# Dividing the probabilities ahead of their transpose in four of six attentions, with the sums from ScalarE

## The chip, the cores and the metric

The kernel runs on the 8 cores of one Trainium2 chip. Each core takes 4 of the 32 batches, and the cores exchange nothing. The metric is the device time of the slowest core, in microseconds; a time is the median of several runs, and a profile is one further execution. Engine names: TensorE (PE; its weight loads PEld), VectorE (DVE), ScalarE (ACT), GpSimd (POOL), SyncE (SP, which issues the DMAs).

## The reference

Four transformer parts run one after another over x (32 x 128 x 256), each with a context of the same shape. In all there are six attentions (numbers 0 to 5) and two feed-forward parts:

```
0, 1  masked self and cross attention, 16 heads of 16, lengths; no output weights; then feed-forward (256)
2, 3  self and cross attention, 16 heads of 16, masks, output weights o2, o3;      then feed-forward (1024)
4     cross attention, 16 heads of 64, output weights o4
5     cross attention, 16 heads of 16, output weights o5
each: scores = q k^T / sqrt(dk) (+ mask);  attn = softmax(scores);  out = attn @ v;  [out @ wo + bo]
      x = layer_norm(x + out) * g + b
```

## The kernel before, in words

A core works on its four batches as four lanes; lane, attention and step make an item. A slot n is one lane in one attention. Per slot: XT turns x (two transposes), K, Q and V are projections, S makes the scores of 16 heads in four PSUM banks (a unit is a bank, four heads, 128 x 512), "max" takes each head's maximum on VectorE (L1170), "exp" runs four ACTIVATEs a unit on ScalarE with the maximum as bias (L951) and writes a buffer Pr, TP turns a unit with four transposes (L619 by way of `turn`), and an engine copies the turned unit back to a Pr buffer: ScalarE (L960) for the units with an odd number and for all of attention 4, VectorE (L1128) for the others; `turned_by` says which.

What follows differs:

- Attentions 0, 1, 2, 3, 5 (narrow). Each head's values in V16 hold 16 value columns, a column of ones and 15 of zeros, so that PV (16 products, L782) yields the context and the sum of the probabilities, 32 rows a head, in one bank. ScalarE copies that to OT (512 columns, L968). E1 turns it back with four transposes, and VectorE takes the reciprocal of the sums (L1190) and multiplies (L1206 or L1202). In attentions 2, 3 and 5 step E2 then turns the divided context again (two transposes), ScalarE copies it to OnT (L975), and E3 multiplies by the output weights. In attentions 0 and 1 GpSimd adds it to x instead.
- Attention 4 (wide). VectorE sums each unit's probabilities (L1177) and takes the reciprocal (L1183), GpSimd multiplies the unit by it in place (L1371, "scale"), and TP waits for that; PVW, two copies to OT and E3 follow.

Behind E3 come the addition of x and LayerNorm: statistics and two products on VectorE (L1250 to xc, L1259 to X), and the inverse root on GpSimd (L1341, L1345). GpSimd also adds bias rows to X (L1364) and spreads keys (L1294).

The order of items on each engine is written out: `PLACES` gives for every engine, attention and step the place of each of the four lanes in one common numbering, and `make_orders` sorts by it. Each engine runs its list in order. `place_banks` and `place_probabilities` derive from the same numbers which of 8 PSUM banks and 14 Pr buffers an item takes, and whom it waits for. Semaphores count: `tile_full` (TensorE), `tile_act` and `tile_dve` (evictions), `probs` (exp), `maxima`.

The DMAs all go out from SP in one list: constants C (L557), x of lane 0, w_k and w_q of attention 0, x of lane 1, w_v, x of lanes 2 and 3 and so on. ScalarE converts the identity and the causal mask from C ahead of its loop (L857, L859); its first eviction is XT of lane 0 (L871).

## Time and profile before

| what | value |
|---|---|
| median of 3 runs | 325.48 us (325.38 to 326.11) |
| the profiled execution's own time | 326.89 us |
| its span on the slowest core (core 0) | 325.0 us |
| spans of the other cores | 321.4 to 323.1 us |
| mean granted TensorE clock of core 0 | 0.996 |
| instructions | 8437 |
| DMA | 17.47 MB in 11240 packets |

The span runs from the first to the last instruction of a core; what lies around it (1.9 us here) belongs to the execution's own time. Matmuls overlap in the pipeline, so a matmul's own duration is longer than the distance to the next, and busy TensorE is no measure of how much it could do; the chain of waits shows the distances. A group of a line gives busy time, mean duration in ns of one instruction, and the idle time ahead of them with what ended it.

### The profile page before, as it was taken

The numbers are of one execution on the slowest core, as the hardware profiler recorded it, in microseconds if no ns is written. First come the engines' busy times: TensorE is split into PE (matmuls) and PEld (weight loads), VectorE is DVE, ScalarE is ACT, GpSimd is POOL, SyncE is SP. The second block draws the span as 40 slices with busy tenths as digits, with TensorE's granted clock in tenths as the row PEclk, the third lists the DMA queues.
The fourth block names the chain that finished last, engine by engine and source line by source line (L and its number), as shares of the span: only waits on it lengthen the run. The fifth ranks groups of instructions, "written<-read, shape, count | busy, mean of one in ns | idle before, by whom it ended". The sixth has DMA issues, their size and how long they took to land.

```text
span 325.0 us, 8437 instructions; the slowest of 8 cores (321.4 to 325.0 us)
## 1 busy us (share of the span) xinstructions
PE 309.3 (95%) x3108; PEld 261.9 (81%) x3108; DVE 206.3 (63%) x468; ACT 209.1 (64%) x667; POOL 100.7 (31%) x159
## 2 busy tenths in 40 slices
PE   1899999999999999999999999999999999999992
PEld 1787888888786898889788899998799888788871
DVE  3264998787867767856688345372435728357776
ACT  2256677867674897658778823683178737189970
POOL 1110335433736423224035125062205505131022
PEclk9999999999999999999999999999999999999998
DMA  6999991000000004000030000000000000000001
GB/s 131 303 327 298 314 311 53 2 8 31 0 2 2 1 3 131 0 2 1 2 132 2 3 0 2 0 2 0 4 1 2 2 0 2 2 1 3 2 2 65
DMA packets 11240, 17.47 MB, mean 54 GB/s; under 512 B 832, under 2 KB 9792, under 8 KB 11072
## 3 DMA queue, kind: packets, MB, share of 16 engines
q1 hardware_dynamic: 11200, 16.94, 16.7%
q8 instruction: 25, 0.41, 0.6%
q14 instruction: 15, 0.12, 0.1%
HBM read 16.41 MB, written 0.52 MB: 52 GB/s over the span
## 4 chain that ended last, share of the span: by engine, by line
PE 87%; DVE 4%; ACT 3%; DMA 3%; issue 1%; POOL 0%; SPq 0%; POOLq 0%; DVEq 0%; ACTq 0%
PE bank L614 49%; PE bank L619 18%; PE bank L756 6%; PE bank L782 6%; ACT Pr L951 3%; DMA W<-w_q 3%; PE bank L731 3%; PE bank L806 2%; DVE nmax L1170 2%; PE bank L751 2%; PE bank L769 1%; DVE Pr L1128 0%; POOL rstd L1341 0%; DVE stats L1240 0%; POOLq L399 0%
## 5 line engine op out<-in xcount | busy, mean ns | idle before, releaser
L951 ACT ACTIVATE Pr<-bank,nmax 128x128 f32<-128x128 f32 x384 | 106.8, 414 | 26.6 <-DVE nmax L1170 26.2
L1170 DVE TENSOR_REDUCE nmax<-bank 128x4 f32<-128x512 f32 x96 | 61.1, 683 | 29.7 <-PE bank L731 11.2
L614 PE MATMUL bank<-XT,W 128*128 128x128 f32 x512 | 66.6, 282 | 3.9 <-DMA W<-w_k 2.7
L614 PEld LDWEIGHTS bank<-XT,W 128*128 128x128 f32 x512 | 63.0, 196 | 8.2 <-issue 6.1
L619 PE MATMUL bank<-C,Pr 128*128 128x128 f32 x384 | 53.7, 275 | 1.1 <-ACT Pr L951 0.8
L619 PEld LDWEIGHTS bank<-C,Pr 128*128 128x128 f32 x384 | 43.3, 141 | 6.7 <-ACT Pr L951 2.6
L960 ACT ACTIVATE Pr<-bank 128x512 f32<-128x512 f32 x56 | 34.6, 653 | 12.6 <-PE bank L619 12.6
L1341 POOL TENSOR_SCALAR rstd<-mv 128x1 f32<-128x1 f32 x32 | 15.5, 485 | 64.8 <-DVE mv L1245 64.8
L1128 DVE COPY Pr<-bank 128x512 f32<-128x512 f32 x40 | 27.3, 687 | 10.3 <-PE bank L619 10.0
L1364 POOL TENSOR_TENSOR X<-X,RV 128x256 f32<-128x256 f32 x20 | 14.5, 728 | 47.9 <-PE bank L619 47.9
L1371 POOL TENSOR_TENSOR Pr<-Pr,wrec 128x512 f32<-128x512 f32 x16 | 16.3, 1039 | 33.2 <-DVE wrec L1183 33.1
L614 PE MATMUL bank<-CT,W 128*128 128x128 f32 x192 | 24.4, 277 | 0.0
L871 ACT ACTIVATE XT<-bank 128x256 f32<-128x256 f32 x32 | 13.1, 414 | 17.3 <-PE bank L619 17.1
L614 PE MATMUL bank<-W,CT 128*128 128x512 f32 (+1 forms) x64 | 23.3, 491 | 0.0
L614 PEld LDWEIGHTS bank<-CT,W 128*128 128x128 f32 x192 | 22.7, 192 | 0.5 <-ACT Pr L960 0.2
L968 ACT ACTIVATE OT<-bank 128x512 f32<-128x512 f32 x28 | 17.9, 639 | 7.9 <-PE bank L782 6.1
L756 PE MATMUL bank<-K,Q 32*128 32x256 f32 x320 | 22.9, 400 | 0.0
L782 PE MATMUL bank<-Pr,V 128*32 128x128 f32 x640 | 21.6, 276 | 0.0
L782 PEld LDWEIGHTS bank<-Pr,V 128*32 128x32 f32 x640 | 16.3, 110 | 4.6 <-issue 3.3
L756 PEld LDWEIGHTS bank<-K,Q 32*128 32x128 f32 x320 | 14.6, 184 | 6.4 <-issue 5.2
L1294 POOL TENSOR_TENSOR K<-K,parity 128x512 f32<-128x512 f32 x12 | 12.5, 1040 | 23.0 <-ACT K L901 15.2
L986 ACT ACTIVATE H<-bank,CB 128x128 f32<-128x128 f32 x40 | 11.8, 381 | 11.9 <-PE bank L614 11.8
(117 smaller groups left out, 471.0 us busy)
## 6 DMA issues: line engine op xcount, KB each, us to landing
RV<-row_vec SPq DMA_DIRECT2D x1, 2304.0 KB, 15.7
W<-w_k SPq DMA_DIRECT2D x5, 256.0 KB, 9.4
W<-w_q SPq DMA_DIRECT2D x5, 256.0 KB, 9.8
W<-w_v SPq DMA_DIRECT2D x5, 256.0 KB, 9.1
W<-w_f SPq DMA_DIRECT2D x1, 1024.0 KB, 8.7
W<-w_g SPq DMA_DIRECT2D x1, 1024.0 KB, 14.0
W<-w_k SPq DMA_DIRECT2D x1, 1024.0 KB, 16.1
W<-w_v SPq DMA_DIRECT2D x1, 1024.0 KB, 16.1
```

The lines of the kernel that those rows point to most:

```text
L614: last = pe.matmul(dst, a, b, start=(k == 0), stop=(k == len(lhsTs) - 1))
L619: last = pe.transpose(dst[:, i * P:(i + 1) * P], src[:, i * P:(i + 1) * P], ident)
L756: last = pe.matmul(scores_of(u)[:, 2 * c * P:2 * (c + 1) * P], q[rows, c * P:(c + 1) * P], k2[rows, c, :, :], start=(square is None and c ...
L782: last = pe.matmul(tile_of(it)[32 * t:32 * t + 32, b * P:(b + 1) * P], on_ring(V16, "value", n)[:, h, :], p[:, at:at + P], start=True, sto ...
L951: last = act.activation(p[:, i * P:(i + 1) * P], scores_of(u)[:, i * P:(i + 1) * P], ACT.Exp, bias=nm[:, i:i + 1])
L960: act.activation(p[:, :], tile_of(it)[:, :], ACT.Copy).then_inc(tile_act, 1)
L968: act.activation(o[:, :], tile_of(it)[:, :], ACT.Copy).then_inc(tile_act, 1)
L1128: dve.tensor_copy(p[:, :], tile_of(it)[:, :]).then_inc(tile_dve, 1)
L1170: dve.tensor_reduce(on_ring(nmax, "max", u)[:, :], scores_of(u)[:, :].rearrange("p (h t) -> p h t", t=P), AX_X, ALU.max, negate=True).then ...
L1341: pool.tensor_scalar(r[:, :], on_ring(mv, "norm", key)[:, 1:2], EPS, None, ALU.add).then_inc(eps_done, 1)
L1364: pool.tensor_tensor(X_b[:, :], X_b[:, :], g0_seen[:, :] if name == "g0" else row(name), ALU.add).then_inc(added, 1)
L1371: pool.tensor_tensor(p, p, on_ring(wrec, "wide", u)[:, :].unsqueeze(2).to_broadcast([P, UH, P]), ALU.mult).then_inc(wide_norm, 1)
```

## The change

In attentions 2, 3 and 5 the probabilities are divided by their sums ahead of TP, as attention 4 did already, and in all four attentions with output weights the sums come from the exponentials' accumulator output (`accum_out`) instead of a reduce. VectorE keeps the reciprocal (now `psum` to `prec`), GpSimd the product. Values lie in V2: a head's 32 columns hold its 16 value columns in the first or second half and zeros elsewhere, so that two heads' products add up in the same 32 rows, and PV gives the context in 256 columns, already turned as E3 needs it. OT, E1 and E2 go from these attentions; ScalarE copies PV to OnT. All turned units are now copied by ScalarE. V16 and V2 are rings of two (V16 was a ring of three), OnT becomes a ring of two. The constants come in two DMAs with a semaphore each. `PLACES` is new throughout.

```diff
-        {"K 1": (269, 787, 853, 898), "K 0": (306, 757, 824, 890), "V 0": (324, 803, 876, 931),
+        {"K 1": (202, 816, 934, 952), "K 0": (240, 733, 846, 900), "V 1": (307, 806, 946, 989),
...
-def turned_by(u):
-    return "ACT" if wide(u // UNITS) or u % 2 else "DVE"
...
-        V16 = ring(3, "V16_", [P, HEADS, 32])
+        V16, V2 = ring(2, "V16_", [P, HEADS, 32]), ring(2, "V2_", [P, HEADS, 32])
...
-        wsum, wrec = ring(4, "wsum", [P, UH]), ring(4, "wrec", [P, UH])
+        psum, prec = ring(4, "psum", [P, UH]), ring(4, "prec", [P, UH])
...
+        def own_columns(v):
+
+
+            return v[:, :, :].rearrange("p (i s) (q d) -> p i (s q) d", s=2, d=DK)[:, :, 0::3, :]
...
-            sp.dma_start(C[:, :], consts[:, :]).then_inc(consts_in, 16)
+            sp.dma_start(C[:, 0:P], consts[:, 0:P]).then_inc(ident_in, 16)
             load_x(0)
             load_weight("k0")
             load_weight("q0")
-            load_x(1)
+            sp.dma_start(C[:, P:C_COLS], consts[:, P:C_COLS]).then_inc(consts_in, 16)
             load_weight("v0")
-            for b in range(2, LANES):
+            for b in range(1, LANES):
                 load_x(b)
...
+                    for c in range(KC):
+                        for parity_of in range(2):
+                            for t in range(4):
+                                h = HU * c + 2 * t + parity_of
+                                u = UNITS * n + t
+                                p, at = Pr[P_HOME[("turned", u)]], heads_of(u).index(h) * P
+                                last = pe.matmul(tile_of(it)[32 * t:32 * t + 32, c * P:(c + 1) * P],
+                                                 on_ring(V2, "value2", n)[:, h, :], p[:, at:at + P],
+                                                 start=(parity_of == 0), stop=(parity_of == 1), skip_group_check=True)
...
-                    if wide(u // UNITS):
-                        pe.wait_ge(wide_norm, done("scale", u))
+                    if att(u // UNITS) in NO_OUT_WEIGHT:
+                        pe.wait_ge(probs, done("exp", u))
                     else:
-                        pe.wait_ge(probs, done("exp", u))
+                        pe.wait_ge(p_scaled, done("scale", u))
...
-                elif kind == "E2":
-
-                    n = it[1]
-                    evicted(("E1", n))
-                    turn(tile_of(it), on_ring(O, "e1", n), KC).then_inc(tile_full, 1)
...
-                        evicted(("E2", n))
-                        parts = split(on_ring(OnT, "e2", n), KC)
+                        evicted(("PV", n))
+                        parts = split(on_ring(OnT, "narrow_pv", n), KC)
...
+            act.wait_ge(ident_in, 16)
+            act.activation(ident_b[:, :], ident, ACT.Copy)
             act.wait_ge(consts_in, 16)
-            act.activation(ident_b[:, :], ident, ACT.Copy)
             at = C_AT["causal"]
...
+                        j = AT["summed"][u]
+                        if j >= len(psum):
+                            act.wait_ge(p_inverted, done("sums", INDEX["summed"][j - len(psum)]))
+                        for i in range(UH):
+                            last = act.activation(p[:, i * P:(i + 1) * P], scores_of(u)[:, i * P:(i + 1) * P], ACT.Exp,
+                                                  bias=nm[:, i:i + 1], accum_out=on_ring(psum, "summed", u)[:, i:i + 1])
                     last.then_inc(probs, 1)
...
-                    dve.tensor_reduce(on_ring(wsum, "wide", u)[:, :],
-                                      Pr[P_HOME[("exp", u)]][:, :].rearrange("p (h t) -> p h t", t=P), AX_X,
-                                      ALU.add).then_inc(wide_sum, 1)
-                    dve.wait_ge(wide_sum, done("wide", u))
-                    if i >= len(wrec):
-                        dve.wait_ge(wide_norm, done("scale", INDEX["wide"][i - len(wrec)]))
-                    dve.reciprocal(on_ring(wrec, "wide", u)[:, :], on_ring(wsum, "wide", u)[:, :]).then_inc(wide_rec, 1)
+                    if i >= len(prec):
+                        dve.wait_ge(p_scaled, done("scale", INDEX["sums"][i - len(prec)]))
+                    dve.reciprocal(on_ring(prec, "sums", u)[:, :], on_ring(psum, "summed", u)[:, :]).then_inc(p_inverted, 1)
```

Three places in the order of instructions follow, before and now. First, SP's queue at the start of the program (C the constants, W a weight, RV and CB bias rows and columns). Before:

```order
L557 DMA C<-consts 128x396
L547 DMA X<-x 128x256
L552 DMA W<-w_k 128x2x256
L552 DMA W<-w_q 128x2x256
L547 DMA X<-x 128x256
L552 DMA W<-w_v 128x2x256
L547 DMA X<-x 128x256 x2
```

and now:

```order
L569 DMA C<-consts 128x128
L559 DMA X<-x 128x256
L564 DMA W<-w_k 128x2x256
L564 DMA W<-w_q 128x2x256
L573 DMA C<-consts 128x268
L564 DMA W<-w_v 128x2x256
L559 DMA X<-x 128x256 x3
```

The greater part of the constants, with the causal mask, has moved behind w_q, and x of lane 1 behind w_v.

Second, TensorE at the end of the program, in attention 5 (C,Pr are transposes of TP, Pr,V is PV, C,OT is E1, C,O is E2, W,OnT is E3). Before:

```order
L619 MATMUL bank<-C,OT 128x128 x4
L782 MATMUL bank<-Pr,V_1 32x128 x16
L619 MATMUL bank<-C,O 128x128 x2
L619 MATMUL bank<-C,OT 128x128 x4
L614 MATMUL bank<-W,OnT 128x256 x2
L619 MATMUL bank<-C,O 128x128 x2
L614 MATMUL bank<-W,OnT 128x256 x2
```

and now:

```order
L806 MATMUL bank<-Pr,V_0 32x128 x16
L631 MATMUL bank<-C,Pr 128x128 x4
L626 MATMUL bank<-W,OnT 128x256 x4
L631 MATMUL bank<-C,Pr 128x128 x12
L806 MATMUL bank<-Pr,V_1 32x128 x16
L626 MATMUL bank<-W,OnT 128x256 x2
```

E1 and E2 are gone; between the last PV and the last E3 no other matmul is left, and three units of TP stand right ahead of that PV.

Third, ScalarE at the same place, with buffer numbers (Pr<-bank,nmax is exp; Pr<-bank alone the copy of a turned unit). Before:

```order
L951 ACTIVATE Pr10<-bank1,nmax4 128x128 x4
L951 ACTIVATE Pr12<-bank5,nmax5 128x128 x4
L968 ACTIVATE OT1<-bank0 128x512
L951 ACTIVATE Pr11<-bank3,nmax6 128x128 x4
L951 ACTIVATE Pr5<-bank6,nmax7 128x128 x4
L960 ACTIVATE Pr6<-bank4 128x512
L975 ACTIVATE OnT0<-bank0 128x256
L968 ACTIVATE OT0<-bank2 128x512
L960 ACTIVATE Pr9<-bank7 128x512
L968 ACTIVATE OT1<-bank4 128x512
```

and now:

```order
L979 ACTIVATE Pr0,psum0<-bank1,nmax4 128x128 x4
L979 ACTIVATE Pr2,psum1<-bank5,nmax5 128x128 x4
L979 ACTIVATE Pr10,psum2<-bank3,nmax6 128x128 x4
L1003 ACTIVATE OnT1<-bank6 128x256
L1003 ACTIVATE OnT0<-bank1 128x256
L979 ACTIVATE Pr3,psum3<-bank0,nmax7 128x128 x4
L988 ACTIVATE Pr11<-bank5 128x512
L988 ACTIVATE Pr5<-bank3 128x512
L988 ACTIVATE Pr1<-bank4 128x512
L988 ACTIVATE Pr6<-bank6 128x512
```

Each exponential now writes a column of psum as well, the OT copies are gone, and all four turned units of the last lane are copied here, one behind another.

## Rows read from the trace of the kernel before

**Rows 1.** The page, part 1: busy time of each engine, share of the span, instructions.

```profile
PE 309.3 (95%) x3108; PEld 261.9 (81%) x3108; DVE 206.3 (63%) x468; ACT 209.1 (64%) x667; POOL 100.7 (31%) x159
```

**Rows 2.** Windows: stretch, length, busy us of PE, PEld, DVE, ACT, POOL, clock.

```profile
15.00:120.00 105.00, 103.58 (x1083) 85.71 (x1083) 78.62 (x188) 75.39 (x248) 39.60 (x64) 1.00 0.33 108
120.00:325.00 205.00, 198.82 (x2003) 170.32 (x2001) 123.22 (x263) 130.37 (x414) 58.77 (x83) 0.99 0.05 14
```

**Rows 3.** The chain that ended last, by line: 15 to 42 us, then 120 to 200 us.

```profile
by line: ACT Pr L951 20.0%; DVE nmax L1170 13.7%; PE bank L614 13.0%; PE bank L756 8.0%; issue 7.0%; PE bank L751 6.8%; PE bank L619 5.1%; DVE Pr L1128 4.4%; PE bank L782 3.7%; DVE K L1057 2.2%; PE bank L769 2.2%; POOL rstd L1345 2.1%; POOL
...
by line: PE bank L614 56.6%; PE bank L619 23.4%; PE bank L782 8.9%; PE bank L756 8.1%; PE bank L751 2.2%; PE bank L769 1.1%
```

**Rows 4.** The same chain in order of time: start us, length us, what (two pieces).

```profile
46.27 0.87 PE bank L619 x8
...
299.70 1.01 PE bank L782 x32
```

**Rows 5.** Groups by line: busy us, mean ns of one, idle before and its releaser.

```profile
L951 ACT ACTIVATE Pr<-bank,nmax 128x128 f32<-128x128 f32 x384 | 106.8, 414 | 26.6 <-DVE nmax L1170 26.2
...
L960 ACT ACTIVATE Pr<-bank 128x512 f32<-128x512 f32 x56 | 34.6, 653 | 12.6 <-PE bank L619 12.6
L1128 DVE COPY Pr<-bank 128x512 f32<-128x512 f32 x40 | 27.3, 687 | 10.3 <-PE bank L619 10.0
...
L968 ACT ACTIVATE OT<-bank 128x512 f32<-128x512 f32 x28 | 17.9, 639 | 7.9 <-PE bank L782 6.1 <-PE bank L806 1.7
...
L1371 POOL TENSOR_TENSOR Pr<-Pr,wrec 128x512 f32<-128x512 f32 x16 | 16.3, 1039 | 33.2 <-DVE wrec L1183 33.1
...
L1177 DVE TENSOR_REDUCE wsum<-Pr 128x4 f32<-128x512 f32 x16 | 10.8, 672 | 1.6 <-ACT Pr L951 1.4
...
L975 ACT ACTIVATE OnT<-bank 128x256 f32<-128x256 f32 x12 | 4.9, 408 | 3.6 <-PE bank L619 3.6
L619 PE MATMUL bank<-C,O 128*128 128x128 f32 x24 | 4.8, 282 | 0.0
...
L1183 DVE RECIPROCAL wrec<-wsum 128x4 f32<-128x4 f32 x16 | 2.9, 178 | 0.6
```

**Rows 6.** Timeline of ScalarE: start us, length us, what, with its count.

```profile
15.03 0.68 ACT L871 ACTIVATE XT<-bank 128x256 f32<-128x256 f32 x2
...
20.53 4.23 ACT L951 ACTIVATE Pr<-bank,nmax 128x128 f32<-128x128 f32 x16 [2.58 <-DVE nmax L1170]
```

**Rows 7.** Tile ne, VectorE's accumulator read: duration in ns min/median/max.

```profile
L1154 DVE DVE_READ_ACCUMULATOR ne<-bank x8: 78/82/84, 16.0 to 82.5; 128x1 f32 x8
```

**Rows 8.** Timeline of the start, 0 to 22 us: mask, XT, first products.

```profile
3.48 0.29 ACT L859 ACTIVATE causal_b<-C 128x128 bf16<-128x128 f32 x1
...
4.86 0.38 ACT L871 ACTIVATE XT<-bank 128x256 f32<-128x256 f32 x1 [1.09 <-PE bank L619]
...
7.53 2.05 PE L614 MATMUL bank<-XT,W 128*128 128x128 f32 x8 [2.71 <-DMA W<-w_k]
...
10.78 2.08 PE L614 MATMUL bank<-XT,W 128*128 128x128 f32 x8 [1.21 <-DMA W<-w_q]
11.11 0.42 DVE L1012 TENSOR_REDUCE absmax<-X 128x1 f32<-128x256 f32 x1 [6.34 <-DMA X<-x]
...
12.65 1.92 PE L614 MATMUL bank<-W,XT 128*128 128x256 f32 x4
...
21.03 1.05 PE L614 MATMUL bank<-XT,W 128*128 128x128 f32 x8
```

**Rows 9.** Timeline, 216 us, a division and LayerNorm; then tile xc, all its instructions.

```profile
216.22 1.04 POOL L1371 TENSOR_TENSOR Pr<-Pr,wrec 128x512 f32<-128x512 f32 x1 [0.15 <-DVE wrec L1183]
...
216.70 0.83 DVE L1250 SCALAR_TENSOR_TENSOR xc<-Y,mv,RV 128x256 f32<-128x256 f32 x1
...
L1250 DVE SCALAR_TENSOR_TENSOR xc<-Y,mv,RV x32: 483/485/835, 35.4 to 320.9; 128x256 f32<-128x256 f32 x32
```

**Rows 10.** The chain in order of time, 312 to 325 us (two pieces).

```profile
315.61 0.61 ACT OT L968
...
318.64 1.15 PE bank L614 x4
```

More of the change, by code:

```diff
@@ L181 @@
     "DVE": (
[25 rows of a table removed]
-         "LN att": (1070, 1047, 1082, 1086), "LN end att": (1078, 1056, 1088, 1089)},
-        {"start steps": 0, "start scales": 28, "wide bias v4": 32, "BT ln1b": 101, "BT lnfb": 103, "BC f0": 112,
-         "start masks": 113, "BV v2": 149, "BC q2": 156, "BC k2": 264, "BV o4": 531},
[12 rows of a table added]
+         "LN end att": (482, 572, 587, 621)},
[14 rows of a table added]
+        {"start steps": 0, "start scales": 27, "wide bias v4": 31, "BT lnfb": 61, "BT ln1b": 71, "start masks": 88,
+         "BC f0": 93, "BC q2": 106, "BV v2": 124, "BC k2": 140, "BV o4": 507},
@@ L329 @@
     "batch": list(range(BATCH)),
-    "wide": [it[1] for it in pick("DVE", {"sums"})],
+    "sums": [it[1] for it in pick("DVE", {"sums"})],
     "scale": [it[1] for it in pick("POOL", {"scale"})],
@@ L998, in _ @@
             dve.memset(minus_b[:, :], -BIG)
-            for i in range(len(V16)):
-                dve.memset(V16[i][:, :, DK:DK + 1], 1.0)
-                last = dve.memset(V16[i][:, :, DK + 1:32], 0.0)
+            for v in V16:
+                dve.memset(v[:, :, DK:DK + 1], 1.0)
+                dve.memset(v[:, :, DK + 1:32], 0.0)
+            for v in V2:
+                last = dve.memset(v[:, :, :], 0.0)
             last.then_inc(constants_done, 1)
```

139 lines of the change are left out of this document (71 added, 68 removed), and 166 rows, old and new, of the table PLACES.

## The prediction

> **What bounds the kernel now.** I read the page's busy times first, then the stages by windows, then the chain of waits, and only then single groups. TensorE is the fullest engine: 309.3 us of the 325.0 us span, with ScalarE (209.1) and VectorE (206.3) near two thirds and GpSimd at 31% [rows 1]. By stage, ScalarE has 75.4 us in the 105 us from 15 to 120 and VectorE 78.6; from 120 to the end they have 130.4 and 123.2 of 205 [rows 2]. The chain tells where that slack matters. From 120 to 200 us it is nothing but matmul lines: TensorE alone sets the pace, and an instruction taken off it there is time won. From 15 to 42 us it is otherwise: the exponentials hold 20.0% of the chain, the maxima 13.7% [rows 3]. So the kernel has three parts: a start that waits for weights, a first attention limited by the hand-over between VectorE and ScalarE, and some 190 us limited by TensorE, with a tail of single steps behind.
>
> **TensorE's saving.** In attentions 2, 3 and 5 (12 slots) the four transposes of E1 and the two of E2 go: 72 instructions, the 24 of E2 being one group [rows 5]. Eight transposes take 0.87 us in the chain, 0.109 each [rows 4], so 72 × 0.109 = 7.8 us. The value products stay 16 a slot; half of them now add onto what the other half wrote. Before, their 32 instructions take 1.01 us [rows 4]; the count and the four column groups are unchanged, so I price that at nothing. Bounds: 0 and another 1.01 us a slot (12 us), if adding forbade all overlap; I take 0, as the projections too add one chunk onto another in the same columns. All of this lies where the chain is pure TensorE: **-7.8 us**.
>
> **ScalarE's load.** It takes over the 40 turned tiles that VectorE copied: 40 × 0.62 (34.6 / 56) = 24.7 us. It loses 12 evictions E2 (4.9 us), and 12 PV evictions shrink from 512 to 256 columns: 12 × (0.64 - 0.41) = 2.8 us [rows 5]. New is the sum: 64 units × 4 = 256 exponentials that also write an accumulator. No row shows that on ScalarE. On VectorE it is an instruction of its own, 82 ns [rows 7]. Bounded by rows: below, 0 (the read hides in the exponential's own end). Above, the read waits until an exponential has ended: sixteen in a row take 4.23 us, so they start every (4.23 - 0.41) / 15 = 0.255 us although each lasts 0.41 [rows 5, 6]; ended ones plus a read would come every 0.49, +0.24 each, 61 us in all. I take 0.08, 20.5 us, which is VectorE's row and close to ScalarE's own fixed part: two XT copies of 256 columns start 0.30 apart, and 256 columns are 0.21 of that (0.62 - 0.41 for 256 more), so some 0.09 is fixed [rows 5, 6]. ScalarE then has 209.1 + 24.7 - 7.7 + 20.5 = 246.6 us. After 120 us: 130.4 + 14.8 (24 copies) - 7.7 + 20.5 = 158 of 197, 80% instead of 64%. From 15 to 120: 75.4 + 16 × 0.62 = 85.3 of 105, while VectorE falls to 78.6 - 16 × 0.68 = 67.7. There the chain held 5.4 us of exponentials and 3.7 of maxima [rows 3]; one grows by a seventh, the other shrinks by as much, +0.2. After 120 us I put one group of four with its reads (1.1 + 0.3 = 1.4 us) on TensorE's path, since tiles now have one evictor that also holds the exponentials. Together **+1.6 us**, bounds -1 and what case C gives.
>
> The Trainium skill, "ScalarE: Activation LUTs", section on what the table load costs, says that back-to-back ACTIVATEs overlap by about 93 ns. Here it is 0.41 - 0.255 = 0.155 us, and the measurement decides. If the read undid just the page's overlap and added its own 0.08, the estimate would be 256 × 0.17 = 44 us of ScalarE.
>
> **VectorE and GpSimd.** VectorE also drops 16 reduces (10.8 us) and gains 48 reciprocals of 0.18; it has slack. GpSimd gets 48 divisions of 1.04 us [rows 5], 50 us: 58.8 + 50 = 109 of 197 after 120 us, 55%. A unit now goes reciprocal, division, transpose: 1.22 us more ahead of TP, while behind PV the steps OT, E1, divide, E2 go. With four lanes interleaved I count both as covered by other lanes' TensorE work. If that cover fails, case D applies. In GpSimd's queue behind a waiting division stand additions to X and rstd of other lanes; in VectorE's, behind a reciprocal, maxima; in ScalarE's, behind an exponential that waits for its sum's buffer (ring of 4), evictions.
>
> **The start.** SP now sends 128 columns of the constants first and the other 268 behind w_q, where X of lane 1 stood. ScalarE converts the causal mask ahead of its loop, so it waits for that second piece, and the first XT eviction stands behind it. The piece lands no sooner than w_q, which released Q at 10.78, and about when X of lane 1 did, 11.11 [rows 8]. Mask and XT copy (0.29 + 0.38) put the first K product near 11.5 instead of 7.53; K and Q at 2.05 and 2.08 put V near 15.6 instead of 12.65: +2.9. The early matmuls run at half pace: eight in 2.05 us against 1.05 at 21.03 [rows 8]. What stood from 12.65 to 15.1 (8 instructions, 2.5 us) should by then run at full pace, 1.3 to 1.4, which gives back 1.1: **+1.8 us**, between 0 and 2.9. X arriving later and the two cleared V2 buffers lie under that.
>
> **The tail.** Today PV's end to E3 of the last lane is 315.61 to 318.64, 3.0 us [rows 10]; one OnT copy (0.41) replaces it, -2.6. Added are reciprocal and division (1.2), four reads (0.3), and four copies one behind another on ScalarE instead of shared (+1.1): **0**, bounds -1.2 (copies off the path) and +2.
>
> **Sum.** Profiled execution 326.9 (span 325.0): - 7.8 + 1.8 + 1.6 + 0 = 322.5. The median of the runs, 325.48, is 1.4 below it, so I expect **321.1 us**.
>
> **The rivals.**
> - **B, the saving comes whole.** For it: engines off TensorE's path have slack, VectorE's relief shortens the maxima in the first stages, and the new order brings the wide keys forward (K 1 of lane 0 from place 269 to 202) as filler. With nothing lost at the start and a tail of -1.2: 325.5 - 7.8 - 1.2 = 316.5. Against: the start's wait is written into ScalarE's code.
> - **C, ScalarE becomes the bound through the accumulator reads; slower.** Place: attentions 2, 4 and 5, where a slot's exponentials and copies weigh most against its matmuls. At +0.24 each it has 130.4 + 7.1 + 61 = 198.5 us of work in a stretch of 197, so TensorE waits for it. From 120: 198.5, the 6.4 us from the last E3 to the end [rows 10], 1.8 from the start and some 4.5 of its own waits (2 to 3%): span 331.2, by the medians **331.7**. It decides from a share of 92%: (0.92 × 197 - 137.5) / 256 = 0.17 us a read. For it: nothing in this trace shows the read short on ScalarE. Against: 0.08 on VectorE.
> - **D, the division stands in TensorE's way.** TP waits in order for GpSimd. 7.8 / 48 = 0.16 us of waiting a unit eats the saving; with the start's 1.8 it ends at 327.3. For it: a LayerNorm step on VectorE beside a division took 0.83 us, where the median is 0.485 [rows 9], and LayerNorm stands ahead of a lane's next XT. Against: in the wide attention the same pair runs already with a chain of matmuls alone. The Trainium skill, "SBUF — State Buffer", section "Who interferes with whom", says that a VectorE instruction with two SBUF inputs contends with a GpSimd instruction that reads SBUF; the 0.83 beside the division of 216.22 agrees.
>
> **How the numbers follow.** Forecast (318.5 to 324.8) 0.40, B 0.23, no change 0.06, D 0.11, C 0.20. Measurement can tell about 0.2%, 0.65 us, from no change: faster 0.63, same 0.06, slower 0.31. The range runs from 315.0 (B with a microsecond less of maxima) to 330.0, into C; some 0.12 lie above it, 0.07 below. The forecast's own range is 318.5 to 324.8.
>
> **What would show it.** TensorE's transposes fall by 72, and the chain between 120 us and the tail stays matmul lines; the first K product starts about 0.7 us behind the second piece of constants; a read of the accumulator stands as a row on ScalarE near 0.08 us, with exponentials 0.33 apart; ScalarE busy near 247 us. It is wrong if exponentials come 0.4 or more apart (C), if TensorE or its weight load waits mostly for the division (D), or if value products take more than 1.1 us a slot.

## The result and the profile after

The changed kernel took 328.78 us (median of 4 runs, 328.52 to 330.92) where the kernel before took 325.80 (325.38 to 326.42) beside it: a ratio of 1.0105, 95% interval [1.0058, 1.0151]. In a second comparison, on another chip, it was 1.0088 [1.0053, 1.0122]. So it is slower by 0.9 to 1.0%, some 3 us, where 4.4 us less were forecast.

A run's time is that of its slowest core, and before that was an outlier: core 0 with 325.0 us, the other seven with 321.4 to 323.1. After, the cores have 324.8 to 327.1. I therefore use two measures below: the ratio of the runs, which is the slowest core's, and the **median core**, the median of the eight spans of a profiled execution: 322.15 before, 326.0 after (326.25 when profiled again). One profile is one execution. Taken over 20 executions beside the later runs, the median core of the kernel before is 322.65, so the profile before is half a microsecond shorter than usual; the change costs the median core 3.1 to 3.7 us by this measure. The first four experiments, marked with a star in the table of runs, ran on a chip of which one die was disturbed in every execution, so only cores 4 to 7 of their profiles are given (326.0 for these cores of the changed kernel, 321.8 before), and in the profiles of e9 and e17 single cores were disturbed.

The busy times after, page part 1, to be held against [rows 1]:

```profile
PE 304.2 (93%) x3036; PEld 253.7 (78%) x3036; DVE 174.7 (53%) x436; ACT 245.0 (75%) x951; POOL 149.7 (46%) x207
```

TensorE has its 72 instructions less. ScalarE has 245.0 us, where 246.6 were forecast. The windows after, as in [rows 2]:

```profile
15.00:120.00 105.00, 102.38 (x1065) 83.75 (x1065) 68.62 (x178) 83.84 (x284) 45.01 (x72) 1.00 0.35 108
120.00:325.00 205.00, 195.48 (x1950) 164.39 (x1948) 101.42 (x241) 158.06 (x664) 102.58 (x125) 1.00 0.04 14
```

After 120 us ScalarE has 158.06 us, as forecast (158), 77% of the stretch. But that is an average. From 120 to 200 us alone ScalarE is nearly full, 74.31 of 80 us on core 1 (stretch, length, busy us of PE, PEld, DVE, ACT, POOL, clock):

```profile
120.00:200.00 80.00, 77.96 (x807) 66.73 (x806) 45.04 (x108) 74.31 (x323) 51.99 (x62) 1.00 0.04 15
```

From 200 to 280 us it has 50.97 of 80, and from 280 to 312 us 25.55 of 32. So a lack of ScalarE's time is a rival in that one stretch; e13 below decides it. The chain of waits, by line, from 120 to 200 us and, in a second answer, from 280 to 312 us:

```profile
by line: PE bank L626 42.1%; PE bank L631 17.4%; PE bank L806 7.1%; PE bank L768 6.0%; POOL Pr L1384 5.4%; issue 4.0%; DVE nmax L1195 2.9%; PE bank L743 2.7%; ACT Pr L979 2.5%; DVE X L1272 2.5%; PE bank L763 2.2%; POOL rstd L1358 1.4%; POOL
...
by line: issue 23.9%; POOL Pr L1384 19.4%; DVE nmax L1195 11.0%; PE bank L626 9.4%; PE bank L830 8.7%; PE bank L768 7.5%; PE bank L631 4.0%; DVE X L1272 3.7%; POOL rstd L1358 3.5%; POOL rstd L1354 3.2%; POOL K L1307 3.1%; POOL X L1377 2.2%;
```

Where the second answer of [rows 3] held matmul lines alone, there now stand the division (POOL Pr), the sums' exponentials (ACT Pr L979) and the end of LayerNorm (DVE X). In the chain of the last attention matmuls are a minority, although TensorE itself stood still for only 2.5 of these 32 us; "issue", 23.9%, is time for which the profile shows no reason. The pieces of the chain in order of time (start us, length us, what) show one such passage:

```profile
286.22 0.18 DVE prec L1204
286.39 0.07 issue
286.46 1.04 POOL Pr L1384
287.50 0.25 issue
287.79 1.04 POOL Pr L1384
288.83 0.52 POOL rstd L1354
289.35 0.07 issue
289.42 0.58 POOL rstd L1358
...
290.09 1.20 DVE X L1272
291.29 0.14 issue
291.42 0.85 PE bank L631 x6
```

Two divisions, then the two small steps of rstd behind them in GpSimd's queue, then the last step of LayerNorm, and only then TensorE's XT. That last step takes 1.2 us. The groups after, as in [rows 5]:

```profile
L979 ACT ACTIVATE Pr<-bank,nmax 128x128 f32<-128x128 f32 x256 | 91.8, 417 | 9.6 <-issue 6.7
L1384 POOL TENSOR_TENSOR Pr<-Pr,prec 128x512 f32<-128x512 f32 x64 | 66.9, 1049 | 57.5 <-DVE prec L1204 57.4
...
L979 ACT ACTIVATION_READ_ACCUMULATOR Pr<-bank,nmax 128x1 f32 x256 | 65.5, 257 | 0.0
...
L1272 DVE SCALAR_TENSOR_TENSOR X<-xc,rstd,RV 128x256 f32<-128x256 f32 x24 | 16.8, 699 | 9.4 <-POOL rstd L1358 9.4
```

The read of the accumulator is a row of its own, 257 ns long. Its price is not its length, as ScalarE's timeline shows (start us, length us):

```profile
182.09 0.45 ACT L979 ACTIVATE Pr<-bank,nmax 128x128 f32<-128x128 f32 x1
182.34 0.29 ACT L979 ACTIVATION_READ_ACCUMULATOR Pr<-bank,nmax 128x1 f32 x1
182.43 0.46 ACT L979 ACTIVATE Pr<-bank,nmax 128x128 f32<-128x128 f32 x1
182.68 0.29 ACT L979 ACTIVATION_READ_ACCUMULATOR Pr<-bank,nmax 128x1 f32 x1
182.77 0.46 ACT L979 ACTIVATE Pr<-bank,nmax 128x128 f32<-128x128 f32 x1
```

The exponentials start 0.34 us apart. Without the sum they start every 0.255 [rows 6]. The next exponential begins before the read has ended, so a read costs ScalarE 0.085 us.

Where TensorE's time went is seen best on one ordinary core. Stretch, length, TensorE's busy us (instructions), clock, DMA share and GB/s on core 1, kernel before:

```profile
0.00:15.00 15.00, 9.38 (x50) 1.00 0.83 227
75.00:120.00 45.00, 44.17 (x419) 1.00 0.01 1
120.00:200.00 80.00, 80.00 (x799) 1.00 0.08 28
200.00:280.00 80.00, 80.00 (x760) 1.00 0.01 2
280.00:312.00 32.00, 31.85 (x394) 1.00 0.01 2
```

and the changed kernel:

```profile
0.00:15.00 15.00, 7.05 (x37) 1.00 0.81 214
75.00:120.00 45.00, 43.14 (x429) 1.00 0.10 31
120.00:200.00 80.00, 77.96 (x807) 1.00 0.04 15
200.00:280.00 80.00, 79.54 (x743) 1.00 0.01 2
280.00:312.00 32.00, 29.51 (x329) 1.00 0.01 2
```

Read the same way on all cores, as medians of the eight: TensorE's busy time fell from 308.2 to 303.3 us, 4.9. Its idle time grew by 2.0 up to 15 us (6.1 to 8.2), by 5.95 between 75 and 312 us (0.94 to 6.89), and by 0.6 from 312 us to its last matmul (0.8 to 1.4). Behind the last matmul there are 5.2 us in both. The sum, -4.9 + 2.0 + 5.95 + 0.6 = 3.65, is the median core's 3.85 but for 0.2. So the saving came and was spent, most of it in the stretch in which the kernel before had no idle time to speak of. (When the changed kernel was profiled again, busy time was 304.0 and the idle time between 75 and 312 us 6.9 again.)

### The profile page after: what moved, and what is told of

Same layout as the page of the kernel before. It is cut to its first block, busy times and chain, and to the rows that moved or that the text cites. A ratio compares the mean times of both kernels' runs of the same rounds, so it can differ in the third digit from the quotient of the medians.

```text
span 327.1 us, 8610 instructions; the slowest of 8 cores (324.8 to 327.1 us)
## 1 busy us (share of the span) xinstructions
PE 304.2 (93%) x3036; PEld 253.7 (78%) x3036; DVE 174.7 (53%) x436; ACT 245.0 (75%) x951; POOL 149.7 (46%) x207
## 4 chain that ended last, share of the span: by engine, by line
PE 67%; ACT 9%; POOL 8%; issue 7%; DVE 6%; DMA 2%; SPq 1%; POOLq 0%; DVEq 0%; ACTq 0%
PE bank L626 38%; PE bank L631 12%; PE bank L768 5%; POOL Pr L1384 5%; ACT Pr L979 3%; DVE nmax L1195 3%; ACT Pr L972 3%; PE bank L806 3%; PE bank L830 2%; PE bank L763 2%; PE bank L743 2%; DMA C<-consts 2%; PE bank L795 2%; ACT Pr L988 1%; DVE X L1272 1%
## 5 line engine op out<-in xcount | busy, mean ns | idle before, releaser
L979 ACT ACTIVATE Pr<-bank,nmax 128x128 f32<-128x128 f32 x256 | 91.8, 417 | 9.6 <-issue 6.7
L1384 POOL TENSOR_TENSOR Pr<-Pr,prec 128x512 f32<-128x512 f32 x64 | 66.9, 1049 | 57.5 <-DVE prec L1204 57.4
L988 ACT ACTIVATE Pr<-bank 128x512 f32<-128x512 f32 x96 | 59.3, 663 | 10.6 <-PE bank L631 10.1
L979 ACT ACTIVATION_READ_ACCUMULATOR Pr<-bank,nmax 128x1 f32 x256 | 65.5, 257 | 0.0
L631 PE MATMUL bank<-C,Pr 128*128 128x128 f32 x384 | 55.5, 276 | 1.5 <-POOL Pr L1384 0.7
L972 ACT ACTIVATE Pr<-bank,nmax 128x128 f32<-128x128 f32 x128 | 36.3, 432 | 1.7 <-DVE nmax L1195 1.7
L1354 POOL TENSOR_SCALAR rstd<-mv 128x1 f32<-128x1 f32 x32 | 14.3, 446 | 37.1 <-DVE mv L1258 37.0
L1204 DVE RECIPROCAL prec<-psum 128x4 f32<-128x4 f32 x64 | 11.1, 173 | 25.7 <-ACT Pr L979 25.1
L1377 POOL TENSOR_TENSOR X<-X,RV 128x256 f32<-128x256 f32 x20 | 14.7, 737 | 20.1 <-PE bank L631 20.1
L1272 DVE SCALAR_TENSOR_TENSOR X<-xc,rstd,RV 128x256 f32<-128x256 f32 x24 | 16.8, 699 | 9.4 <-POOL rstd L1358 9.4
L891 ACT ACTIVATE XT<-bank 128x256 f32<-128x256 f32 x32 | 12.8, 406 | 11.6 <-PE bank L631 11.5
L631 PE MATMUL bank<-C,X 128*128 128x128 f32 x64 | 13.0, 291 | 8.6 <-DMA X<-x 4.9
L1358 POOL TENSOR_TENSOR rstd<-rstd,half 128x1 f32<-128x1 f32 x32 | 18.1, 565 | 2.7
```

The lines of the kernel that those rows point to most:

```text
L631: last = pe.transpose(dst[:, i * P:(i + 1) * P], src[:, i * P:(i + 1) * P], ident)
L972: last = act.activation(p[:, i * P:(i + 1) * P], scores_of(u)[:, i * P:(i + 1) * P], ACT.Exp, bias=nm[:, i:i + 1])
L979: last = act.activation(p[:, i * P:(i + 1) * P], scores_of(u)[:, i * P:(i + 1) * P], ACT.Exp, bias=nm[:, i:i + 1], accum_out=on_ring(psum, ...
L988: act.activation(p[:, :], tile_of(it)[:, :], ACT.Copy).then_inc(tile_act, 1)
L1272: dve.scalar_tensor_tensor(out=X[lane(b)][:, :], in0=on_ring(xc, "norm", key)[:, :], scalar=on_ring(rstd, "norm", key)[:, 0:1], in1=row(LN ...
L1354: pool.tensor_scalar(r[:, :], on_ring(mv, "norm", key)[:, 1:2], EPS, None, ALU.add).then_inc(eps_done, 1)
```

## The experiments

Ratios are to the kernel before on the same chip. In the column "against" stands what the median core gained or lost against the changed kernel (326.25), for e10 and e16 against the kernel before (322.15), and for the starred runs cores 4 to 7 against cores 4 to 7. The last column is the median core once more, as the median over the executions from which the ratio is formed (4 to 12 of them; for the starred runs cores 4 to 7 over all executions). The kernel before has 322.65 to 323.0 there, and 322.6 beside the starred runs. e2, e3, e5, e6, e11 to e15 and e17 leave out work that the result needs, so they are measures and not candidates.

| run | what is different | ratio, 95% interval | median core, us | against | median core, many executions |
|---|---|---|---|---|---|
| c0 | nothing | 1.0088 [1.0053, 1.0122] | 326.25 | | 326.35 |
| e1* | start as before | | 324.85 | -1.15 | 325.6 |
| e2* | no division in 2, 3, 5 | | 322.7 | -3.3 | 322.65 |
| e3* | no sums | | 324.0 | -2.0 | 323.75 |
| e4* | turned tiles shared | | 335.35 | +9.35 | 335.85 |
| e5 | neither division nor sums | 0.9930 [0.9896, 0.9964] | 321.15 | -5.1 | 321.05 |
| e6 | division beside the path | 1.0055 [1.0020, 1.0090] | 324.8 | -1.45 | 325.05 |
| e7 | division on VectorE | 1.0299 [1.0261, 1.0336] | 332.7 | +6.45 | 332.7 |
| e8 | division behind LayerNorm | 1.0153 [1.0117, 1.0189] | 328.7 | +2.45 | 328.5 |
| e9 | e8 and start as before | 1.0173 [1.0124, 1.0222] | 327.3 | +1.05 | 327.6 |
| e10 | kernel before, new start | 0.9989 [0.9968, 1.0009] | 324.1 | +1.95 | 324.1 |
| e11 | e6 and e8 | 1.0019 [0.9985, 1.0054] | 323.75 | -2.5 | 323.75 |
| e12 | e2 again | 0.9978 [0.9946, 1.0009] | 322.75 | -3.5 | 322.5 |
| e13 | e3 again | 0.9994 [0.9962, 1.0026] | 323.6 | -2.65 | 323.6 |
| e14 | attention 5 bare | 0.9955 [0.9927, 0.9983] | 323.3 | -2.95 | 323.2 |
| e15 | e11, no sums | 0.9923 [0.9890, 0.9957] | 321.7 | -4.55 | 321.7 |
| e16 | kernel before, ScalarE copies all | 1.0249 [1.0207, 1.0291] | 331.55 | +9.4 | 331.4 |
| e17 | attentions 2, 3 bare | 0.9985 [0.9953, 1.0018] | 324.1 | -2.15 | 323.9 |

After the result my theory was D: TensorE stands for the division, through the longer way of a unit and through LayerNorm, which the division slows. Its rivals were R (the sums on ScalarE), S (the start), T (one engine copies all turned tiles) and O (the new written order).

### One part at a time: e1 to e4

**e1**, the start as it was:

```diff
-            sp.dma_start(C[:, 0:P], consts[:, 0:P]).then_inc(ident_in, 16)
+            sp.dma_start(C[:, :], consts[:, :]).then_inc(consts_in, 16)
             load_x(0)
             load_weight("k0")
             load_weight("q0")
-            sp.dma_start(C[:, P:C_COLS], consts[:, P:C_COLS]).then_inc(consts_in, 16)
+            load_x(1)
             load_weight("v0")
...
```

> The changed kernel with the start of the kernel before: the constants in one piece ahead of X, X of lane 1 ahead of w_v, one wait of ScalarE for them; everything else as changed. Theory S (the later start is a plain shift that nothing behind it takes up; V of lane 0 starts about 1.7 us later than before on the typical core, its mask product about 2.5): 2.3 to 2.5 us less than the changed kernel, 326.4, so that 0.6 or so of the 3.0 lost remain. Theory D (the kernel is held later, by the division and what waits for it): what the start gives is taken up by waits further on, under 1 us less.

Cores 4 to 7 gained 1.15 us, half of what theory S gave; e10 below measures the start better.

**e2**, without the division in the three attentions:

```diff
+for _a in (2, 3, 5):
+    for _i in range(UNITS):
+        PLACES["POOL"][_a].pop(f"scale {_i}")
...
-                    if att(u // UNITS) in NO_OUT_WEIGHT:
+                    if not wide(u // UNITS):
                         pe.wait_ge(probs, done("exp", u))
...
```

> Leaves out the division of the probabilities in attentions 2, 3 and 5 (48 of the 64; the output is that of unnormalised probabilities there); the sums and the reciprocals stay, and the transposes wait for the exponentials. Theory D (TensorE stands for the division: 6.0 us of its idle time between 75 and 312 us and the slower LayerNorm steps beside it): 4 to 6 us less than the changed kernel, 323 to 325, X of LayerNorm back from 0.70 to about 0.55 us an instruction. Theory R (ScalarE's sums) or T (one engine copying all turned tiles): under 1.5 us less, 327.3 or more, TensorE's idle time as before.

**e3**, without the sums:

```diff
-                                                  bias=nm[:, i:i + 1], accum_out=on_ring(psum, "summed", u)[:, i:i + 1])
+                                                  bias=nm[:, i:i + 1])
...
+            for sums in psum:
+                dve.memset(sums[:, :], 128.0)
```

> Leaves out the summing: the 256 exponentials of attentions 2 to 5 write no accumulator, and the reciprocals are taken of a constant 128; waits, divisions and order stay. Theory R (ScalarE's added 256 times 0.09 us, exponentials 0.345 apart instead of 0.255, stands in TensorE's way): 23 us less on ScalarE and 3 us or more less in all, 325.8 or below. Theory D (latency of reciprocal and division): a unit's chain is only 0.35 us shorter, 0.5 to 1 us less in all, 328.

**e4**, the turned tiles shared again:

```diff
...
+moved("ACT", "DVE", (0, 1, 2, 3, 5), ("TP 0", "TP 2"), 0.5)
...
```

> The changed kernel with the turned tiles 0 and 2 of attentions 0, 1, 2, 3 and 5 copied by VectorE again (40 of 96), at the places at which ScalarE had them. Theory T (one evictor that also holds the exponentials): ScalarE 25 us less busy, TensorE's idle time of 1.9 us between 75 and 120 us falls to 0.8 as before, 2 us or more less in all, 326.8 or below. Theory D: within 1 us of the changed kernel on either side, as a copy on VectorE now stands ahead of reciprocals and LayerNorm.

On cores 4 to 7 e2 gained 3.3 us, between D's 4 to 6 and the 1.5 of the others, and e3 2.0: more than theory D had left for the sums, less than R wanted. Both were run again (e12, e13). e4 fell under no theory: 9.35 us more. TensorE's waits after 15 us on core 4 of e4 (what waits, for whom, us, times, longest):

```profile
PE bank L640 <- DVE X L1288: 5.3, 7, 1.4
PE bank L815 <- DVE Pr L1169: 2.8, 3, 2.4
```

VectorE had over 100 us to spare, yet a copy that stands in its queue ahead of LayerNorm makes X late, and XT waits for X. T as "too much work for ScalarE" is thereby not refuted, but this edit can't test it: as I read it, the order was written for another sharing of the work.

### Both together, and the two ways in which a division costs: c0, e5 to e7

**c0** is the changed kernel once more, beside e5 to e7.

> The changed kernel, not edited, as the measure for the three runs beside it. All theories: 1.0% above the kernel before, 3.0 to 3.5 us, typical core 326.

It came as expected, at 1.0088.

**e5** is e2 and e3 in one.

> Leaves out the summing in attentions 2 to 5 and the division in attentions 2, 3 and 5 together; the reciprocals (of a constant) stay, so does the start. In the runs made singly the cores of the undisturbed die ended 3.3 us (division) and 2.0 us (summing) before those of the changed kernel (326.0). If both act as a delay of the same units in TensorE's queue (theory D): they add, 320 to 321 on such a core, 5 us below the changed kernel, and TensorE's idle time between 75 and 312 us goes from 6.0 to about 1. If each only moves the wait on to a third place (the order of the work, theory O): no less than the division alone, 322.7.

With e2 and e3 they add (3.3 and 2.0 against 5.1 us of the median core); with the repeats below (3.5 and 2.65) about 1 us is shared. And 0.9930 is faster than the kernel before. TensorE on core 1 of e5, to compare with the two windows above:

```profile
120.00:200.00 80.00, 79.14 (x820) 1.00 0.06 18
200.00:280.00 80.00, 80.00 (x755) 1.00 0.01 2
280.00:312.00 32.00, 31.31 (x336) 1.00 0.02 6
```

**e6** lets GpSimd make the divisions of attentions 2, 3 and 5 on tiles that nobody reads:

```diff
...
+                        p = spare[:, :].rearrange("p (h t) -> p h t", t=P)
+                    to = p if wide(u // UNITS) else on_ring(beside, "scale", u)[:, :].rearrange("p (h t) -> p h t", t=P)
...
-                    pool.tensor_tensor(p, p, on_ring(prec, "sums", u)[:, :].unsqueeze(2).to_broadcast([P, UH, P]),
+                    pool.tensor_tensor(to, p, on_ring(prec, "sums", u)[:, :].unsqueeze(2).to_broadcast([P, UH, P]),
```

> In attentions 2, 3 and 5 the transposes wait for the exponentials alone, and GpSimd makes the same 48 multiplications, at the same places and behind the same reciprocals, from a spare tile into two others that nobody reads (so the probabilities stay undivided there). GpSimd's work and its traffic stay, TensorE's wait for it goes. If the wait is what costs: as without the division, 322.7 on an undisturbed core, 3.3 below the changed kernel. If it is the slowing of VectorE's LayerNorm beside GpSimd: as the changed kernel, 326, with X of LayerNorm still near 0.70 us.

The time fell between the two theories: 1.45 us of the 3.5 that no division gives. So the wait is less than half of it. It hardly shows as idle time: TensorE's between 75 and 312 us is 6.7 in e6 and 6.9 in the changed kernel. It shows in busy time. If each matmul is counted with the time by which it lengthens TensorE's busy time, the turned tiles take 46.3 us in the changed kernel and 45.0 in e6 (44.9 before): a transpose of a turned tile lasts 0.28 us by itself, but the next follows after 0.12, so a wait shorter than the difference leaves no gap. X stayed at 0.70 us, as the collision theory said. The timeline of the changed kernel shows the collision, once with the division first and once with X first:

```profile
199.99 0.47 DVE L1272 SCALAR_TENSOR_TENSOR X<-xc,rstd,RV 128x256 f32<-128x256 f32 x1
200.15 1.21 POOL L1384 TENSOR_TENSOR Pr<-Pr,prec 128x512 f32<-128x512 f32 x1 [0.33 <-DVE prec L1204]
...
289.42 0.57 POOL L1358 TENSOR_TENSOR rstd<-rstd,half 128x1 f32<-128x1 f32 x1
...
289.96 1.04 POOL L1384 TENSOR_TENSOR Pr<-Pr,prec 128x512 f32<-128x512 f32 x1
...
290.09 1.19 DVE L1272 SCALAR_TENSOR_TENSOR X<-xc,rstd,RV 128x256 f32<-128x256 f32 x1 [0.74 <-POOL rstd L1358]
```

Whichever starts first keeps its length (0.47, 1.04), and the other is lengthened (1.21, 1.19): X ends 0.28 us behind the end of the division. On core 1 of the changed kernel a division ran ahead of X eight times, by 0.14 to 0.51 us, and each time X ended 0.28 us behind it. It is no accident that they meet. rstd and the division stand one behind the other in GpSimd's queue, and rstd's end releases X: the division starts at once, X 0.13 us later. The Trainium skill, "SBUF — State Buffer", section "Who interferes with whom", says that issue order, and not the shape of the operations, decides who blocks; the rows agree, as in each the one that started first kept its length.

**e7** gives the divisions to VectorE:

```diff
...
+                    dve.tensor_tensor(p, p, r[:, :].unsqueeze(2).to_broadcast([P, UH, P]), ALU.mult).then_inc(p_scaled, 1)
...
```

> All 64 divisions by VectorE, right behind the reciprocal, in place of GpSimd: VectorE about 64 times 0.65 us = 42 more (175 to 217), GpSimd 67 less. A unit's way from exponential to transpose is shorter by 0.4 us and one hand-over. Theory D (latency and contention): 1 to 3 us less than the changed kernel. Theory O (the written order leaves no place for more work on VectorE, as the run with shared copies showed with 9 us more): more than the changed kernel.

No X stood beside a division any more, and it cost 6.45 us more. TensorE on core 4 now waited 6.2 us for X. I read this as e4 once more: VectorE's queue, and not its load, is what LayerNorm can't bear.

### The collision taken out: e8, e9, e11; the start by itself: e10

**e8** holds back a division that directly follows an rstd in GpSimd's queue; the table NORM_AHEAD names these 11 of the 64:

```diff
...
+                    if NORM_AHEAD[u]:
+                        pool.wait_ge(normed, done("norm_end", NORM_AHEAD[u]))
                     pool.wait_ge(p_inverted, done("sums", u))
```

> The changed kernel; where a division stands directly behind rstd in GpSimd's queue (11 of 64), GpSimd first waits for the LayerNorm's last step on VectorE (X from xc, rstd and RV), which took 1.18 us where a division started 0.14 us ahead of it and 0.47 to 0.51 alone. If that collision is what holds X and so XT (theory D, its LayerNorm half): these X steps take 0.5 us again, the four TensorE waits for X (1.2, 0.2, 1.0 and 1.4 us on core 1) shrink by up to 0.7 each, 2.0 to 2.5 us less than the changed kernel, 1.002 to 1.003 of the kernel before. If the collision is a bystander and the late division itself counts: the division now comes 0.6 us later, 0 to 1 us more than the changed kernel.

X was at 0.495 us and the theory fell all the same: 2.45 us more, which is over the 0 to 1 of the other theory too. TensorE's waits from 120 to 312 us, in the changed kernel (core 3):

```profile
PE bank L631 <- DVE X L1272: 3.7, 4, 1.4
PE bank L631 <- POOL Pr L1384: 0.7, 2, 0.4
```

and in e8 (core 4):

```profile
PE bank L633 <- POOL Pr L1388: 4.1, 6, 1.4
PE bank L633 <- DVE X L1274: 1.4, 3, 0.7
```

The wait for X fell by 2.3 us, as foretold; the wait for the division rose by 3.4. So in the changed kernel the division already ends about when its transpose comes up, and a delay of it is TensorE's.

**e11** has e6's and e8's edits, so that no transpose waits for the delayed division. The ring of four `prec` still ties reciprocals, and through them exponentials, to GpSimd.

> The divisions of attentions 2, 3 and 5 made on spare tiles, with the transposes waiting for the exponentials alone (the probabilities there stay undivided), and GpSimd's divisions held behind the LayerNorm's last step where they followed its rstd. If wait and collision are the whole price of the division: as without the division, 3.3 us less than the changed kernel, where the wait alone gave 1.2 (typical core) to 1.8 (median). If a third part is left (GpSimd's queue, in which additions and rstd stand behind a division): 2 to 2.7 less.

2.5 us less than the changed kernel: 1.45 for the wait and 1.05 for the collision (1.3 and 1.3 over many executions). That is the case in which a third part of the division's price is left. **e9** has e8's and e1's edits.

> The same with the start of the kernel before (constants in one piece). By theory D and theory S together: 2.0 to 2.5 and another 1.2 (the undone start alone, on the cores of an undisturbed die) less than the changed kernel, within 0.5 us of the kernel before. If the collision does not count: 1.2 us less than the changed kernel alone, 1.005 of before.

The old start gave the median core 1.4 us over e8 (0.9 over many executions); the ratios of e8 and e9 can't be told apart, and both theories had put e9 below the changed kernel. **e10** puts the new start (e1's diff turned round) into the kernel before.

> The kernel before with the new start alone: constants in two pieces, the second behind w_q, X of lane 1 behind w_v, two waits of ScalarE. Theory S (the mask product of lane 0 comes 2 to 3 us later on the typical core, less what full pace gives back): 1.2 to 2 us more than the kernel before, 1.004 to 1.006. If a later start is taken up further on: no difference.

The median core loses 1.95 us, 1.4 over many executions, and the run loses nothing (0.9989). The cores of e10 have 323.0 to 325.1, and the slowest of before was at 325.0 already. That is not chance: over 20 executions the slowest core of the kernel before, now this one and now that, ended 2.4 us behind the median core, over 12 of e10 only 0.9. So S holds for a core, not for the time.

### The parts measured, and their place: e12 to e15, e17

**e12** and **e13** are e2 and e3 on another chip.

> Leaves out the division in attentions 2, 3 and 5, as the earlier run whose times were all disturbed. On that run's undisturbed cores it ended 3.3 us before the changed kernel; taken from 1.009 to 1.0105 of the kernel before this is 0.998 to 1.000. With wait and collision alone gone it was 1.002. Theory D (the division is the larger part of the loss): 1.000 or below. Theory R (the sums are the larger part): 1.004 or above.

> Leaves out the summing in attentions 2 to 5, as the earlier run whose times were all disturbed: there the undisturbed cores ended 2.0 us before the changed kernel, 1.003 to 1.004 of the kernel before. Theory D: 1.003 to 1.006. Theory R: 1.001 or below.

The division is worth 3.5 us of the median core and the sums 2.65; by the ratios the two can't be told apart. Each met its own theory's bound (1.000 for D, 1.001 for R), so neither theory stands alone: the sums are more than D had left for them, the division more than R had. The exponentials' group in e13, to be held against 91.8 us above:

```profile
L979 ACT ACTIVATE Pr<-bank,nmax 128x128 f32<-128x128 f32 x256 | 71.7, 408 | 12.1 <-issue 9.2
```

20.1 us of ScalarE, 0.079 a read. The stretch in which ScalarE was nearly full shows whether they cost as load (core 1 of e13, as above):

```profile
120.00:200.00 80.00, 78.07 (x809) 66.97 (x808) 44.91 (x108) 66.38 (x207) 51.48 (x62) 1.00 0.06 19
```

ScalarE falls from 74.31 to 66.38 us there, and TensorE gains 0.1 (77.96 to 78.07). It gains 0.5 in each of the other three: from 75 to 120 us (43.14 to 43.62), from 200 to 280 (79.54 to 80.00) and from 280 to 312 (29.51 to 29.99), where ScalarE had 64 to 81% of the time. So it is not the full ScalarE that TensorE stands for. That the sums cost as delay, since a unit of four exponentials hands on 0.3 us later and what is queued behind it on ScalarE too, fits this but is not shown by itself.

**e15** is e11 without the sums.

> The run with divisions on spare tiles, nobody waiting for them and none beside a LayerNorm's last step (1.002), and the summing left out as well; GpSimd still makes the 48 divisions. If the sums cost what their run said, about 2 us: 0.995 to 0.997. If reads and division share the same waits, so that little is left once the division is off the path: 1.000 to 1.002. What is missing to 0.993 (both left out) is GpSimd's queue and its traffic.

The sums are worth 2.05 us there. By the ratios (0.9923 and 0.9930) GpSimd's 48 divisions cost nothing once no transpose waits for them and none stands beside X, but the cores show a rest: the median core over many executions is 321.7 against e5's 321.05, and on core 1 TensorE has 78.20 of the 80 us from 120 to 200 against 79.14. With the sums in place it is the same, 78.08 in e11 against 79.00 in e12, and 323.75 against 322.5 us. In all other stretches from 75 to 312 us e11 and e12 are within 0.1 us, and so are e15 and e5. The longest wait of TensorE that e15 and e11 have and e5 and e12 lack (core 1 of e15):

```profile
PE bank L634 <- ACT Pr L991: 0.7, 1, 0.7
```

It is for ScalarE's copy of a turned tile. Whether GpSimd's queue or the ring of `prec` makes it late stays open.

**e14** leaves out both in attention 5, **e17** in attentions 2 and 3:

```diff
...
+                            kept = dict(accum_out=on_ring(psum, "summed", u)[:, i:i + 1]) if att(u // UNITS) != 5 else {}
...
```

> Leaves out the summing and the division in attention 5 alone (4 of 12 slots of the changed form); attentions 2 and 3 stay as changed. Leaving both out everywhere gave 5.2 us against the changed kernel. If the loss sits at the end, where no other lane's work is left to cover a unit's way (2.49 us of TensorE's idle time between 280 and 312 us against 0.69 without both): 2.5 us or more less than the changed kernel, 1.002 or below. If it is spread over the slots: a third, 1.7 us less, 1.004 to 1.005.

> Leaves out summing and division in attentions 2 and 3 (8 of the 12 slots of the changed form); attentions 4 and 5 keep both. Both left out everywhere gave 1.6% against the changed kernel, in attention 5 alone 1.3%. If the loss sits in attention 5: 0.3 to 0.5% less than the changed kernel, 1.004 to 1.006. If slots count alike: 1.1% less, 0.998.

By the spans they add to the whole: 2.95 + 2.15 = 5.1, which leaves nothing for the sums of attention 4, left out in e5 alone. Attention 5 loses 0.74 us a slot, the others 0.27. The ratios (1.3% and 1.0% against the changed kernel, 1.6% together) do not add, but each is uncertain by 0.3%. Both theories were too simple: the loss is nearly three times as dense in attention 5, and is no small thing elsewhere. Between 280 and 312 us, core 1 of e14 stands still for 0.7 us, against 2.5 in the changed kernel:

```profile
280.00:312.00 32.00, 31.30 (x341) 1.00 0.02 6
```

### Who copies the turned tiles: e16

```diff
...
+moved("DVE", "ACT", (0, 1, 2, 3, 5), ("TP 0", "TP 2"), 0.5)
...
```

> The kernel before with its 40 turned tiles of VectorE copied by ScalarE instead, at the places at which VectorE had them; nothing else. It asks why even without summing and division only 2.3 us are won where 72 transposes go. Theory T (one engine that holds the exponentials and copies every turned tile makes TensorE wait): 2 us or more above the kernel before, 1.006 or more. If it is the new written order or the gaps between steps: within 1 us, 0.997 to 1.003. It is an upper bound, as the kernel before's order was written for shared copies.

9.4 us more (8.4 over many executions), beyond theory T's 2, as upper bound: TensorE waits 4.2 us for ScalarE's copies of turned tiles, where it waited 1.1 before. e4 said the same of the other direction (9.35). Each written order bears only the sharing for which it was written, so what the single evictor costs under the new order can't be read from either and stays open.

## Why the prediction was wrong

**TensorE's saving (-7.8).** The 72 instructions went, and the value products kept their price (32 in 1.01 us, in the chain after as in [rows 4]). If each instruction is counted with the time by which it lengthens TensorE's busy time, the 72 took 8.9 us in the kernel before. But the busy time fell by 4.9 only: instructions of unchanged number took 4.0 more, the turned tiles 1.4, the products of XT 1.0, XT itself 0.9. A matmul that comes after a wait lengthens the busy time by more than one in a row: the two of an XT add some 0.4 us behind a wait and 0.22 in a row. For the turned tiles this is the wait for the division, as they fall back to 45.0 us without it (e5, e6, e12). The rest is not: with neither division nor sums (e5) the products of XT still take 61.4 us and XT 9.6, as in the changed kernel (61.4 and 9.4) and not as before (60.4 and 8.5). With the new start alone (e10) they are as before. So these 2 us come with the new order, the new form of the slots or the single evictor, and no run separates the three.

**ScalarE's load (+1.6).** Its sizes were right: 0.08 a read (measured 0.079 and 0.085, although the read's row is 257 ns long and not 0.08 as foretold), 158 us after 120. The average hid a stretch: from 120 to 200 us ScalarE has 93%, over the 92% at which rival C was to decide, but without the sums TensorE gained only 0.1 us there (e13). The step that failed is that I turned the load into a loss by a single group of four, 1.4 us. The sums alone cost 2.65 us of the median core.

**VectorE and GpSimd (0).** Here the forecast failed most. I wrote that reciprocal and division, 1.22 us more ahead of TP, are covered by other lanes' TensorE work. In the runs the division cost 3.5 us: 1.45 for waits, 1.05 for X beside it, and a last 1.0 (1.3, 1.3 and 1.25 over many executions). The ratios can't tell the last part from nothing, but it stands as 0.9 us of TensorE's time between 120 and 200 us with the sums and without them, and its cause is open. The cover was looked for in the average share of four lanes. But the queues are in order, and in attention 5, where no next stage fills in, TensorE waited 2.5 us in 32.

**The start (+1.8).** Near for a core: 1.95 by the profiles, 1.4 over many executions, and the first K product came 0.66 us behind the second piece of constants on core 3, as said. The piece itself came earlier than I had put it (K at 9.29, not 11.5). For the time it was 0 (0.9989): the sum was made on core 0, the slowest of that profile, but the new start delays the ordinary cores and leaves the slowest, whichever it is, where it was.

**The tail (0).** TensorE's idle time behind 312 us grew by 0.6, within its bounds.

**The rivals.** D, with a chance of 0.11 and 327.3 us, came nearest, and both its parts are shown: the wait, and LayerNorm beside a division. It said that TensorE would wait mostly for the division. Directly it waits 0.7 us for that, beside the 1.3 by which the turned tiles are lengthened, and 3.7 for X. Its bound, that 0.16 us a unit eats the saving, was small enough to have asked for a larger chance. The sums, which I had put under C as an engine's load, acted, as far as the runs show, as D's mechanism does, by delay.

**What stays open.** With division and sums both left out the median core ended 2.95 us below that of e10, which has the same start (321.15 against 324.1), where 7.8 were to come. So division and sums explain why the change loses, and 4.85 us of the forecast saving are missing even without them. Between these two TensorE's busy time fell by 6.0 us (308.3 to 302.3), and its idle time rose by 2.0 between 75 and 312 us (0.9 to 2.9) and by 0.8 ahead of that and behind it. Whether the single evictor, the new form or the new order causes it, no run could separate. None of the versions beat the kernel before with all its work done; attention 5 in its old form beside 2 and 3 in the new one was not tried.

## What to carry to other kernels

Where queues are in order and the bound engine is full, price an added step by whose turn comes while it runs, not by the load of its engine: ScalarE at 77% and GpSimd at 50% (after 120 us) cost 5 us here, and the sums cost least in the stretch in which ScalarE was fullest. Nor need a wait show as idle time of the bound engine: 1.3 us of them lay hidden in the busy time of the turned tiles. Look at what stands next to a new instruction in its own queue, as that neighbour's end may release just the instruction with which it collides. And before a delay is put into a sum, see whether the slowest core is the one that it delays.

## What was not expected of the hardware

- A sum on ScalarE is an instruction of its own with a row of 257 ns, of which only 0.08 us is lost to the next exponential. The row's length times 256 would have been 65.5 us; 20.1 were measured.
- VectorE's step with xc and RV took 1.18 to 1.20 us beside a division that started 0.13 us ahead of it, 0.47 alone, and 0.47 also where it started first; then the division took 1.21 in place of 1.04.
- The same program starts differently on each core: in the kernel before the first product of the causal mask came at 17.36 us on core 0 and at 13.76 to 15.48 on the others, in the changed one at 16.43 to 18.50.
